# A gated scan with layer norms and a quantised product: x's transposes by DMA in place of TensorE

## The chip, the cores and the metric

The kernel runs on one core of a Trainium2 chip. The metric is the device time of one execution, in microseconds, as a median over runs. Before the change it is 1510.19 us, over 3 runs from 1505.89 to 1510.85.

## What is computed

Two sequences of 8192 tokens with 512 features go through two blocks with a residual each. All arithmetic is to float32 accuracy:

```python
n = layernorm(x)                        # over the 512 features
z = sigmoid(n @ Wz + bz)                # Wz: 512 x 512 (a fast and a slow half)
h_tilde = n @ Wh + bh
h = scan(1 - z, z * h_tilde)            # h[t] = (1-z[t]) h[t-1] + z[t] h_tilde[t]
y = sigmoid(h @ Wg + bg) * h
x = x + layernorm(y)
t = layernorm(x) @ H                    # H: Hadamard 512 x 512
s = max(|t|) / 7 per token
out = x + layernorm(clip(round(t / s), -8, 7) * s @ ternary(weight).T)
```

## The kernel before

The work is cut into tiles of 128 tokens by 512 features. Four tiles are a chunk, the two sequences take turns chunk by chunk, and eight tiles are one turn of the hardware loop (`BODY`). There are 128 tiles. The program is a software pipeline written by hand: each engine runs slots s = -5 to 142, and in slot s it works on several tiles at once, each at another stage. The lags are constants (`XN = TX = 4`: in slot s, x of tile s+4 is normalised and transposed; `QV = TT = -11`: the quantisation of tile s-11; `SUM = -13`: the last sum of tile s-13). The order of the instructions in a slot is the order in each engine's `slot` function, the engines run in order, and semaphores connect them. The slots up to 23 and the last ones are unrolled, those between run in a hardware loop of eight slots.

A slot in the middle, engine by engine:

- TensorE: the ternary product of a tile (bankF), transposes of y (bankY), transposes of the butterflies (`t_transposed`, bankT), ten of twelve passes of the z product (bankZ), the Hadamard product (bankK, eight short passes), the last two z passes, the h product (bankH, twelve), **four float32 transposes of normalised x into bankA** (`x_transposed`), four bfloat16 transposes of the levels q into bankT (`levels_transposed`), and the gate product (bankG, twelve). The z, h and gate products have three passes per block: operands are split into float16 halves, hi x hi, hi x lo, lo x hi. The products work feature-major and take a whole chunk of 512 tokens as moving operand, so the z product of a chunk's first slot needs x of all its four tiles.
- ScalarE: gate (L449), xn, the normalised x (`norm_x`, L456), tT_hi (`t_hi`, L463), z (L469), q_plus_magic (`levels`, L483), 1-z (L475), q (L488), tn (`norm_t`, L497), **xT_hi, the high half of transposed x (`x_hi`, L505), read from bankA**, qT (L513), ffn_normed (L519), h_hi (`state_hi`, L526).
- VectorE: ffn_out (L708), statistics of y and of ffn_out, tT_lo (`t_lo`, L724), four aggregations (`batch`, L740), h_lo (`state_lo`, L697), absmax of bankK (`levels_max`, L745), q_scale and q_inverse (L751, L756), y (L719), the sum with y (L761), statistics of x (L777), the last sum (L702), z times h (L782), statistics of the sum (L769), the scan (L789), **xT_lo, the low half of x (`x_lo`, L796)**. In the first slots (s from -3 to -1) x_lo runs one slot late.
- GpSimd: the small chain from variances to 1/std (L341 to L352), then two butterfly stages of the Hadamard transform (L359, L360, L366, L367), which take tn of ScalarE.
- SyncE: gives out all loads of x (1 MB for eight tiles' half, two of them per turn) and all stores (256 KB per tile). A store waits for the tile's last sum; a load waits until the four stores ahead in its place of the ring of 32 tiles have landed. Before the change its program is a loop of its own, not tied to slots.

At the start the weights are loaded, scaled and split by ScalarE and VectorE between the slots of the first tiles (the functions named `ahead`, which run ahead of a slot's own work).

Of the kernel before, what the change touches and what calls it, by code (L numbers as in the profile page):

```python
# [19 lines left out]
F32 = mybir.dt.float32  # L20
F16 = mybir.dt.float16
# [33 lines left out]
def sandwich(nc, x, W_zf, b_zf, W_hf, b_hf, W_zs, b_zs, W_hs, b_hs, W_g, b_g, weight, had, out):  # L55
# [57 lines left out]
    with ExitStack() as ctx:  # L113
# [20 lines left out]
        xn = sb("xn", [P, 2, D], F32)  # L134
        xT_hi = sb("xT_hi", [P, 2, NB, D], F16)
        xT_lo = sb("xT_lo", [P, 2, NB, D], F16)
# [90 lines left out]
        xn_ready, xT_ps, xT_hi_ready, xT_ready = sem("xn_ready"), sem("xT_ps"), sem("xT_hi_ready"), sem("xT_ready")  # L227
# [36 lines left out]
        def _(sp):  # L264
            steps = N // BODY
# [5 lines left out]
            def load(step, place, c):  # L271

                if isinstance(step, int):
                    src, dst = x_p[c, step, :, :, :], ring[:, place, c, :, :]
                else:
                    src = x_p[c, bass.ds(step, 1), :, :, :].rearrange("a p i d -> (a p) i d")
                    dst = ring[:, bass.ds(place, 1), c, :, :].rearrange("p a i d -> p (a i) d")
                sp.dma_start(dst, src).then_inc(x_in[c], 16)

            def store(step, place, c):  # L280

                for i in range(NB):
                    sp.wait_ge(out_ready, step * BODY + (c * NB + i + 1))
                    if isinstance(step, int):
                        dst, src = out_p[c, step, i, :, :], ring[:, place, c, i, :]
                    else:
                        dst = out_p[c, bass.ds(step, 1), i, :, :].rearrange("a p d -> (a p) d")
                        src = ring[:, bass.ds(place, 1), c, i, :].rearrange("p a d -> p (a d)")
                    sp.dma_start(dst, src).then_inc(stored[i], 16)
                for i in range(NB):  # L290
                    sp.wait_ge(stored[i], step * (16 * B) + 16 * (c + 1))

            for step in range(held):
                for c in range(B):

                    if (step, c) == (0, 1):
                        sp.wait_ge(got_h, 32)
                    if (step, c) == (1, 0):
                        sp.wait_ge(got_g, 16)
                    if step:  # L300
                        sp.wait_ge(x_in[c], 16 * step)
                    load(step, step, c)
            with sp.Fori(0, steps // held - 1) as turn:
                with sp.Fori(0, held) as place:
                    for c in range(B):
                        store(turn * held + place, place, c)
                        sp.wait_ge(x_in[c], (turn * held + place) * 16 + 16 * held)
                        load(turn * held + place + held, place, c)
            for step in range(steps - held, steps):
                for c in range(B):  # L310
                    store(step, step % held, c)
# [62 lines left out]
        def _(act):  # L374
# [77 lines left out]
            def norm_x(k, kj, b, bj):  # L452
                stats(b)
                if after(k, 2):
                    act.wait_ge(xT_ps, k - 1)
                nc.scalar.activation(xn[:, kj % 2, :], x_tile(k), ACT.Identity,  # L456
# [43 lines left out]
            def x_hi(k, kj):  # L500
                c, i = kj // NB, kj % NB
                act.wait_ge(xT_ps, k + 1)
                if after(k, BODY):
                    act.wait_ge(h_ps, chunk_end(k, kj) - BODY)
                nc.scalar.activation(xT_hi[:, c, :, i * P:(i + 1) * P],  # L505
# [23 lines left out]
            def slot(s, j):  # L529
# [18 lines left out]
                if active(s + TT):  # L548
                    t_hi(s + TT, (j + TT) % BODY)
# [545 lines left out]
```

## Time and profile before

| | before |
|---|---|
| median of 3 runs | 1510.19 us |
| the profiled execution's span | 1507.0 us |
| TensorE busy | 1420.0 us (94%) |
| VectorE busy | 1358.2 us (90%) |
| ScalarE busy | 1004.5 us (67%) |
| GpSimd busy | 847.3 us (56%) |
| TensorE clock granted, mean | 0.991 |
| moved by DMA | 72.65 MB, 48 GB/s |

"Busy" is the time in which an engine has at least one instruction in work. Neighbouring instructions overlap by some hundredths of a microsecond in the records, and matmuls by more, so the step from one start to the next tells what an instruction holds its engine for. A row of the timeline gives start, length, engine, line, operation, what is written from what, and in brackets the idle time of the engine just ahead and what ended it.

### The profile page before, as it was taken

How to read it: one execution, taken by the hardware profiler on the slowest of the kernel's cores; microseconds unless marked ns; L12 is line 12 of the kernel's file. 1: busy time of each engine (PE TensorE's matmuls, PEld its weight loads, DVE VectorE, ACT ScalarE, POOL GpSimd, SP SyncE). 2: the span in 40 equal slices, each digit the busy share in tenths (PEclk: the TensorE clock that was granted, in tenths of full speed). 3: DMA queues.
4: the chain of work that ended last, by engine and by line, in shares of the span. 5: the costliest groups of instructions: out<-in, count | busy, mean ns of one | idle time of the engine just before them, and what ended most of it. 6: DMA issues, size and time to landing. Idle time of an engine off the chain costs nothing.

```text
span 1507.0 us, 29290 instructions
## 1 busy us (share of the span) xinstructions
PE 1420.0 (94%) x8115; PEld 768.4 (51%) x8237; DVE 1358.2 (90%) x3034; ACT 1004.5 (67%) x1566; POOL 847.3 (56%) x1646
## 2 busy tenths in 40 slices
PE   3999999999999999999999999999999999999975
PEld 1455555555555555555555555555555555554432
DVE  6778999999999999999999999999999999998875
ACT  3556776767767676676767667676776767666564
POOL 3335565555656555565655656565565656556433
PEclk9999999999999999999999999999999999999997
DMA  9000011111111111111111110111111010000001
GB/s 315 29 1 2 21 57 50 57 50 50 36 41 56 49 56 50 50 31 46 56 49 49 56 50 29 48 56 49 50 56 50 28 49 28 21 22 29 22 36 49
DMA packets 39053, 72.65 MB, mean 48 GB/s; under 512 B 2716, under 2 KB 5160, under 8 KB 38952
## 3 DMA queue, kind: packets, MB, share of 16 engines
q1 hardware_dynamic: 35328, 67.12, 12.4%
q10 hardware_dynamic: 3624, 4.53, 1.0%
q14 instruction: 80, 0.66, 0.2%
q8 instruction: 21, 0.34, 0.1%
HBM read 38.08 MB, written 33.55 MB: 48 GB/s over the span
## 4 chain that ended last, share of the span: by engine, by line
PE 42%; POOL 22%; issue 19%; DVE 12%; ACT 3%; POOLq 1%; DVEq 1%; DMA 1%; ACTq 0%
PE bankZ L928 12%; PE bankH L928 11%; PE bankG L928 8%; POOL rsqrt L343 4%; POOL butterfly L360 3%; POOL butterfly L367 3%; POOL butterfly L359 3%; PE bankT L886 3%; PE bankF L944 3%; POOL minus_mean_rstd L348 2%; POOL var_eps L341 2%; DVE bn_stats L729 2%; DVE ffn_out L708 2%; DVE bn_stats L712 2%; DVE mean_var L740 2%
## 5 line engine op out<-in xcount | busy, mean ns | idle before, releaser
L469 ACT ACTIVATE z<-bankZ,z_bias,z_scale 128x512 f32<-128x512 f32 x128 | 99.5, 777 | 297.9 <-PE bankZ L928 297.8
L341 POOL TENSOR_TENSOR var_eps<-mean_var,eps 128x4 f32<-128x4 f32 (+2 forms) x146 | 71.0, 486 | 376.0 <-DVE mean_var L740 375.7
L359 POOL TENSOR_TENSOR butterfly<-tn 128x256 f32<-128x256 f32 x118 | 85.8, 727 | 211.3 <-ACT tn L497 211.3
L928 PE MATMUL bankZ<-xT_hi,wz_hi 128*128 128x512 f16 x512 | 195.8, 382 | 5.1 <-DVE xT_lo L796 5.1
L928 PE MATMUL bankZ<-xT_lo,wz_hi 128*128 128x512 f16 x512 | 195.8, 382 | 0.0
L928 PE MATMUL bankZ<-xT_hi,wz_lo 128*128 128x512 f16 x512 | 195.6, 382 | 0.0
L928 PE MATMUL bankH<-xT_hi,wh_hi 128*128 128x512 f16 x512 | 194.2, 379 | 0.0
L928 PE MATMUL bankG<-h_lo,wg_hi 128*128 128x512 f16 x512 | 194.1, 379 | 0.0
L928 PE MATMUL bankH<-xT_hi,wh_lo 128*128 128x512 f16 x512 | 194.1, 379 | 0.0
L928 PE MATMUL bankG<-h_hi,wg_hi 128*128 128x512 f16 x512 | 194.1, 379 | 0.0
L928 PE MATMUL bankG<-h_hi,wg_lo 128*128 128x512 f16 x512 | 194.1, 379 | 0.0
L928 PE MATMUL bankH<-xT_lo,wh_hi 128*128 128x512 f16 x512 | 194.1, 379 | 0.0
L789 DVE TENSOR_TENSOR_SCAN h_scaled<-one_minus_z,h_scaled,z_times_h 128x512 f32<-128x512 f32 x120 | 185.6, 1546 | 0.1
L366 POOL TENSOR_TENSOR butterfly<-butterfly 128x256 f32<-128x256 f32 x118 | 171.7, 1455 | 10.2 <-POOL butterfly L360 1.9
L526 ACT ACTIVATE h_hi<-h_scaled 128x512 f16<-128x512 f32 x128 | 80.8, 631 | 120.9 <-DVE h_scaled L789 120.9
L343 POOL TENSOR_TENSOR rsqrt<-var_eps,minus_half 128x4 f32<-128x4 f32 (+2 forms) x146 | 138.5, 949 | 11.4
L745 DVE TENSOR_REDUCE absmax<-bankK 128x1 f32<-128x512 f32 x128 | 88.4, 690 | 48.8 <-PE bankK L1000 42.5
L708 DVE TENSOR_TENSOR ffn_out<-bankF,w_row 128x512 f32<-128x512 f32 x128 | 88.5, 691 | 28.0 <-PE bankF L944 17.4
L944 PE MATMUL bankF<-ternary,qT 128*128 128x512 bf16 x391 | 106.9, 383 | 7.2 <-ACT qT L513 0.7
L497 ACT ACTIVATE tn<-x_ring,minus_mean_rstd,rstd 128x512 f32 (+1 forms) x128 | 103.2, 806 | 13.0 <-POOL minus_mean_rstd L352 13.0
L761 DVE SCALAR_TENSOR_TENSOR x_ring<-bankY,rstd,x_ring 128x512 f32 (+1 forms) x128 | 95.5, 746 | 16.0 <-POOL rstd L345 15.7
L519 ACT ACTIVATE ffn_normed<-ffn_out,minus_mean_rstd,rstd 128x512 f32<-128x512 f32 x128 | 104.5, 817 | 5.8 <-POOL minus_mean_rstd L352 5.8
(157 smaller groups left out, 3474.4 us busy)
## 6 DMA issues: line engine op xcount, KB each, us to landing
x_ring<-in_x SPq DMA_DIRECT2D x32, 1024.0 KB, 5.4
out_dram<-x_ring SPq DMA_DIRECT2D x128, 256.0 KB, 2.0
raw_g<-in_W_g ACTq DMA_DIRECT2D x1, 1024.0 KB, 10.0
y<-in_weight ACTq DMA_DIRECT2D x1, 1024.0 KB, 5.0
y<-in_W_zf ACTq DMA_DIRECT2D x1, 512.0 KB, 7.3
y<-in_W_zs ACTq DMA_DIRECT2D x1, 512.0 KB, 8.2
y<-in_W_hf ACTq DMA_DIRECT2D x1, 512.0 KB, 9.1
y<-in_W_hs ACTq DMA_DIRECT2D x1, 512.0 KB, 10.1
```

The costliest lines, as they stand in the source:

```text
L341: gp.tensor_tensor(ve[:, cols_], var, eps4[:, cols_], ALU.add).then_inc(pool, 1)
L343: gp.tensor_tensor(rt[:, cols_], ve[:, cols_], mhalf[:, cols_], ALU.pow).then_inc(pool, 1)
L359: gp.tensor_tensor(u1[:, 0:D // 2], lo, hi, ALU.add)
L366: gp.tensor_tensor(v2[:, :, 0, :], v1[:, :, 0, :], v1[:, :, 1, :], ALU.add)
L469: nc.scalar.activation(z_sb[:, :], pZ[:, :], ACT.Sigmoid, bias=z_bias[:, 0, b:b + 1], scale=z_scale[:, 0, b:b + 1]).then_inc(z_ready, 1)
L497: nc.scalar.activation(tn[:, :], x_tile(k), ACT.Identity, bias=nb[:, bj, 2:3], scale=rs[:, bj, 2:3]).then_inc(tn_ready, 1)
L519: nc.scalar.activation(fn[:, :], fb[:, :], ACT.Identity, bias=nb[:, bj, 3:4], scale=rs[:, bj, 3:4]).then_inc(fn_ready, 1)
L708: v.tensor_tensor(fb[:, :], pF[:, :], w_row[:, :], ALU.mult).then_inc(f_ready, 1)
L761: v.scalar_tensor_tensor(x_tile(k), pY[:, :], rs[:, bj, 1:2], x_tile(k), ALU.mult, ALU.add).then_inc(t_ready, 1)
L789: v.tensor_tensor_scan(hs[:, c, b, :], a_sb[:, :], zh_sb[:, :], 0.0 if first else hs[:, c, b, D - 1:D], ALU.mult, ALU.add).then_inc(h_read ...
L928: last = nc.tensor.matmul(ps[:, :], *operands[n], start=n == 0, stop=n == 3 * NB - 1)
L944: last = nc.tensor.matmul(pF[:, :], qT[:, p, b * P:(b + 1) * P], tern[:, b, :], start=b == 0, stop=b == NB - 1)
```

## The change

Normalised x is no longer transposed by TensorE. ScalarE writes it, token-major, into the PSUM bank (bankA, or bankK for tiles 1 and 3) in which the transposes used to arrive. ScalarE rounds it to a float16 high half in a new tile of SBUF, `x_split`, VectorE subtracts for the low half beside it, and one transposing DMA per tile, given out by SyncE, writes both halves (128 x 1024 float16, 256 KB) into `xT`. The z product waits for the DMAs' semaphore instead of VectorE's. The transposes `x_transposed` leave TensorE's slot. On ScalarE the high half moves from behind tn to behind tT_hi. On VectorE the low half moves from behind the scan to behind h_lo, ahead of absmax, and the extra lag in the first slots is gone. SyncE's program is written out slot by slot, with the transpose of tile s+4, then the store of tile s-13, and every fourth slot the wait for the stores and the next load; the first loads are spread over the first slots.

The core of the diff:

```diff
@@ tiles
-        xn = sb("xn", [P, 2, D], F32)
-        xT_hi = sb("xT_hi", [P, 2, NB, D], F16)
-        xT_lo = sb("xT_lo", [P, 2, NB, D], F16)
+        xs = sb("x_split", [P, 2, 2, D], F16)
+        xT = sb("xT", [P, 2, 2, NB, D], F16)
@@ SyncE
+            def store(k):
+
+                step, c, i = k // BODY, k % BODY // NB, k % NB
+                sp.wait_ge(out_ready, k + 1)
+                sp.dma_start(out_p[c, step, i, :, :], ring[:, step % held, c, i, :]).then_inc(stored[i], 16)
...
+            def refill(step, c):
+
+                all_stored(step, c)
+                sp.wait_ge(x_in[c], (step + held) * 16)
+                load(step + held, c)
+
+            def x_transposed(k, kj):
+
+                c, i = kj // NB, kj % NB
+                sp.wait_ge(xs_ready, k + 1)
+                if after(k, 1):
+                    sp.wait_ge(xT_in, k * 16)
+                if after(k, BODY):
+                    sp.wait_ge(h_ps, chunk_end(k, kj) - BODY)
+                dst = xT[:, c, :, :, i * P:(i + 1) * P].rearrange("p h b t -> p (h b) t")
+                src = xs[:, kj % 2, :, :].rearrange("p h d -> p (h d)")
+                sp.dma_start_transpose(dst, src).then_inc(xT_in, 16)
+
+            def slot(s):
+                if active(s + TX):
+                    x_transposed(s + TX, (s + TX) % BODY)
+                k = s + (SUM_END if ending(s) else SUM)
+                if left(k, SUM) if ending(s) else active(k):
+                    store(k)
+                    step, c = (k - 1) // BODY, (k - 1) % BODY // NB
+                    if k % NB == 0 and k > 0 and step + held < N // BODY:
+                        refill(step, c)
...
+            def first_loads(s):
+
+                if s == FIRST:
+                    load(0, 0)
+                    sp.wait_ge(got_h, 32)
+                    load(0, 1)
+                if s in range(-3, -3 + 4 * (held - 1), 2):
+                    step, c = 1 + (s + 3) // 4, (s + 3) % 4 // 2
...
+            for s in range(FIRST, LAST + 1):
+                first_loads(s)
+                slot(s)
@@ ScalarE
             def norm_x(k, kj, b, bj):
                 stats(b)
-                if after(k, 2):
-                    act.wait_ge(xT_ps, k - 1)
-                nc.scalar.activation(xn[:, kj % 2, :], x_tile(k), ACT.Identity,
+                if isinstance(k, int) and 2 <= k < 5:
+                    act.wait_ge(xs_ready, k - 1)
+                elif after(k, 5):
+                    act.wait_ge(xs_ready, k)
+                nc.scalar.activation((pK if early(k) else pA)[:, :], x_tile(k), ACT.Identity,
                                      bias=nb[:, bj, 0:1], scale=rs[:, bj, 0:1]).then_inc(xn_ready, 1)
...
             def x_hi(k, kj):
-                c, i = kj // NB, kj % NB
-                act.wait_ge(xT_ps, k + 1)
-                if after(k, BODY):
-                    act.wait_ge(h_ps, chunk_end(k, kj) - BODY)
-                nc.scalar.activation(xT_hi[:, c, :, i * P:(i + 1) * P],
-                                     (pK if early(k) else pA)[:, :].rearrange("p (b t) -> p b t", b=NB), ACT.Copy)\
-                    .then_inc(xT_hi_ready, 1)
+                act.wait_ge(xn_ready, k + 1)
+                if after(k, 2):
+                    act.wait_ge(xT_in, (k - 1) * 16)
+                nc.scalar.activation(xs[:, kj % 2, 0, :], (pK if early(k) else pA)[:, :], ACT.Copy)\
+                    .then_inc(xs_hi_ready, 1)
...
                 if active(s + TT):
                     t_hi(s + TT, (j + TT) % BODY)
+                if active(s + TX):
+                    x_hi(s + TX, (j + TX) % BODY)
                 if active(s):
                     z_sigmoid(s, j % NB)
...
-                if active(s + TX):
-                    x_hi(s + TX, (j + TX) % BODY)
@@ VectorE
             def x_lo(k, kj):
-                c, i = kj // NB, kj % NB
-                ve_.wait_ge(xT_hi_ready, k + 1)
-                v.tensor_tensor(xT_lo[:, c, :, i * P:(i + 1) * P],
-                                (pK if early(k) else pA)[:, :].rearrange("p (b t) -> p b t", b=NB),
-                                xT_hi[:, c, :, i * P:(i + 1) * P], ALU.subtract).then_inc(xT_ready, 1)
+                ve_.wait_ge(xs_hi_ready, k + 1)
+                v.tensor_tensor(xs[:, kj % 2, 1, :], (pK if early(k) else pA)[:, :], xs[:, kj % 2, 0, :],
+                                ALU.subtract).then_inc(xs_ready, 1)
...
                     state_lo(s + HL, (j + HL) % BODY)
+                if active(s + TX):
+                    x_lo(s + TX, (j + TX) % BODY)
                 if active(s + QV):
                     levels_max(s + QV)
...
                     scan(s, j // NB, j % NB)
-
-                if isinstance(s, int) and -3 <= s < 0:
-                    x_lo(s + TX - 1, (j + TX - 1) % BODY)
-                if not isinstance(s, int) or -1 <= s < N - TX:
-                    x_lo(s + TX, (j + TX) % BODY)
@@ TensorE
                     if passes.start == 0:
-                        pe.wait_ge(xT_ready, chunk_end(s, j))
+                        pe.wait_ge(xT_in, chunk_end(s, j) * 16)
...
                     hadamard_product(s, j)
                     z_product(s, j, slice(10, 3 * NB))
                     h_product(s, j)
-                    x_transposed(s, j)
```

## Rows read from the trace of the kernel before

**Rows 1.** Windows: a middle slot and a late one; busy us (x instructions) of each engine.
```profile
core 0: us, PE busy (x) PEld busy (x) DVE busy (x) ACT busy (x) POOL busy (x), PEclk, DMA share, GB/s
688.59:699.59 11.00, 10.78 (x63) 5.92 (x64) 10.40 (x24) 7.63 (x13) 6.56 (x13) 1.00 0.06 24
1368.43:1379.55 11.12, 10.54 (x61) 5.41 (x61) 9.59 (x21) 7.01 (x12) 6.55 (x14) 1.00 0.06 24
```

**Rows 2.** Waits of the whole span: total us, times, longest us.
```profile
POOL butterfly L359 <- ACT tn L497: 211.3, 118, 2.1
...
DVE absmax L745 <- PE bankK L1000: 42.5, 103, 0.5
```

**Rows 3.** Timeline of ScalarE in that middle slot: start, length, what.
```profile
689.32 0.60 ACT L463 ACTIVATE tT_hi<-bankT 128x512 f16<-128x512 f32 x1
...
692.36 0.78 ACT L469 ACTIVATE z<-bankZ,z_bias,z_scale 128x512 f32<-128x512 f32 x1 [2.44 <-PE bankZ L928]
693.04 0.78 ACT L483 ACTIVATE q_plus_magic<-bankK,magic,q_inverse 128x512 f32<-128x512 f32 x1
...
694.38 0.71 ACT L488 ACTIVATE q<-q_plus_magic,magic 128x512 bf16<-128x512 f32 x1
694.99 0.80 ACT L497 ACTIVATE tn<-x_ring,minus_mean_rstd,rstd 128x512 f32 x1
```

**Rows 4.** Timeline of VectorE in the same slot.
```profile
689.95 0.69 DVE L724 TENSOR_TENSOR tT_lo<-bankT,tT_hi 128x512 f16<-128x512 f32 x1
...
690.86 0.66 DVE L697 SCALAR_TENSOR_TENSOR h_lo<-h_scaled,h_hi 128x512 f16<-128x512 f32 x1
691.92 0.69 DVE L745 TENSOR_REDUCE absmax<-bankK 128x1 f32<-128x512 f32 x1 [0.41 <-PE bankK L1000]
...
692.84 0.16 DVE L756 RECIPROCAL q_inverse<-q_scale 128x1 f32<-128x1 f32 x1
...
696.74 1.62 DVE L789 TENSOR_TENSOR_SCAN h_scaled<-one_minus_z,h_scaled,z_times_h 128x512 f32<-128x512 f32 x1
698.28 0.66 DVE L796 TENSOR_TENSOR xT_lo<-bankA,xT_hi 128x512 f16<-128x512 f32 x1
699.06 0.69 DVE L708 TENSOR_TENSOR ffn_out<-bankF,w_row 128x512 f32<-128x512 f32 x1
```

**Rows 5.** Timeline of GpSimd in the same slot.
```profile
695.87 0.73 POOL L359 TENSOR_TENSOR butterfly<-tn 128x256 f32<-128x256 f32 x1 [1.86 <-ACT tn L497]
...
697.36 1.52 POOL L366 TENSOR_TENSOR butterfly<-butterfly 128x256 f32<-128x256 f32 x1
698.84 0.72 POOL L367 TENSOR_TENSOR butterfly<-butterfly 128x256 f32<-128x256 f32 x1
```

**Rows 6.** Timeline of TensorE in the same slot, transposes into bankA and bankT.
```profile
694.74 0.60 PE L886 MATMUL bankA<-ident,xn 128*128 128x128 f32 x4
695.18 0.39 PE L1027 MATMUL bankT<-ident,q 128*128 128x128 bf16 x4
...
699.62 0.66 PE L886 MATMUL bankT<-ident,butterfly 128*128 128x128 f32 x4 [0.16 <-POOL butterfly L367]
```

**Rows 7.** DMA issues: queue, KB each, median us from issue to landing.
```profile
x_ring<-in_x SPq DMA_DIRECT2D x32, 1024.0 KB, 5.4
out_dram<-x_ring SPq DMA_DIRECT2D x128, 256.0 KB, 2.0
...
y<-in_W_hs ACTq DMA_DIRECT2D x1, 512.0 KB, 10.1
```

**Rows 8.** Timelines of VectorE, ScalarE and TensorE at the start.
```profile
19.96 0.18 DVE L740 BATCH_NORM_AGGREGATE mean_var<-bn_stats 128x2 f32<-128x6 f32 x1
...
20.28 0.69 DVE L777 BATCH_NORM_STATS2 bn_stats<-x_ring 128x6 f32<-128x512 f32 x1
...
22.02 0.81 ACT L456 ACTIVATE xn<-x_ring,minus_mean_rstd,rstd 128x512 f32<-128x512 f32 x1
22.74 0.58 ACT L505 ACTIVATE xT_hi<-bankK 128x512 f16<-128x512 f32 x1
...
34.17 0.58 PE L928 MATMUL bankZ<-xT_hi,wz_hi 128*128 128x512 f16 x1 [2.50 <-DVE xT_lo L796]
```

More of the change, by code:

```diff
@@ L226, in sandwich @@
         pool = sem("pool_stats")
-        xn_ready, xT_ps, xT_hi_ready, xT_ready = sem("xn_ready"), sem("xT_ps"), sem("xT_hi_ready"), sem("xT_ready")
+        xn_ready, xs_hi_ready, xs_ready, xT_in = sem("xn_ready"), sem("xs_hi_ready"), sem("xs_ready"), sem("xT_in")
         z_ps, h_ps = sem("z_ps"), sem("h_ps")
@@ L264, in _ @@
         def _(sp):
-            steps = N // BODY
             held = RING // BODY
@@ L269, in _ @@
             out_p = out.rearrange("b (m i p) d -> b m i p d", i=NB, p=P)
[L271 to L289, printed above, removed]
+            def load(step, c):
+                sp.dma_start(ring[:, step % held, c, :, :], x_p[c, step, :, :, :]).then_inc(x_in[c], 16)
@@ L290, in store, with all_stored @@
+            def store(k):
+                step, c, i = k // BODY, k % BODY // NB, k % NB
+                sp.wait_ge(out_ready, k + 1)
+                sp.dma_start(out_p[c, step, i, :, :], ring[:, step % held, c, i, :]).then_inc(stored[i], 16)
+            def all_stored(step, c):
                 for i in range(NB):
                     sp.wait_ge(stored[i], step * (16 * B) + 16 * (c + 1))
[L293 to L297, printed above, removed]
+            def refill(step, c):
+                all_stored(step, c)
+                sp.wait_ge(x_in[c], (step + held) * 16)
+                load(step + held, c)
@@ L298, in _ @@
                     if (step, c) == (1, 0):
                         sp.wait_ge(got_g, 16)
[L300 to L308, printed above, removed]
@@ L309, in _ @@
-            for step in range(steps - held, steps):
-                for c in range(B):
-                    store(step, step % held, c)
+                    sp.wait_ge(x_in[c], 16 * step)
+                    load(step, c)
+            for s in range(FIRST, LAST + 1):
+                first_loads(s)
+                slot(s)
+            for c in range(B):
+                all_stored(N // BODY - 1, c)
         @block.gpsimd
@@ L975, in z_product @@
                     if passes.start == 0:
-                        pe.wait_ge(xT_ready, chunk_end(s, j))
+                        pe.wait_ge(xT_in, chunk_end(s, j) * 16)
                         if after(s, 1):
                             pe.wait_ge(a_ready, s)
-                    three(pZ, wz_hi, wz_lo, xT_hi[:, j // NB, :, :], xT_lo[:, j // NB, :, :], block_of(j), z_ps,
+                    three(pZ, wz_hi, wz_lo, xT[:, j // NB, 0, :, :], xT[:, j // NB, 1, :, :], block_of(j), z_ps,
                           passes)
@@ L1008, in h_product @@
                         pe.wait_ge(weights, 2)
-                    three(pH, wh_hi, wh_lo, xT_hi[:, j // NB, :, :], xT_lo[:, j // NB, :, :], block_of(j), h_ps)
-            def x_transposed(s, j):
-                if active(s + TX):
-                    k = s + TX
-                    pe.wait_ge(xn_ready, k + 1)
-                    if isinstance(k, int) and 2 <= k < 4:
-                        pe.wait_ge(xT_ready, k - 1)
-                    elif after(k, 4):
-                        pe.wait_ge(xT_ready, k)
-                    transposes(pK if early(k) else pA, xn[:, (j + TX) % 2, :], xT_ps)
+                    three(pH, wh_hi, wh_lo, xT[:, j // NB, 0, :, :], xT[:, j // NB, 1, :, :], block_of(j), h_ps)
             def levels_transposed(k):
```

## Prediction

> **What bounds the kernel now.** I read the windows first. A slot in the middle (one tile enters, one leaves) lasts 11.00 us, with TensorE busy for 10.78 and VectorE for 10.40 of it [rows 1]. That looks like a TensorE bound, but the second window says otherwise. It is a late slot in which no x is normalised, transposed or split any more; TensorE has less to do (10.54), VectorE 9.59, and the slot is longer, 11.12 us. So taking x's transposes off TensorE doesn't by itself shorten a slot.
>
> The waits name the loop [rows 2]: GpSimd's first butterfly waits for ScalarE's tn 118 times (211.3 us), and VectorE's absmax waits for TensorE's bankK (42.5 us, 0.41 a time). The timelines of one slot close it. TensorE transposes the butterflies into bankT at 688.63 and at once after their end; ScalarE takes tT_hi at 689.32 and ends 689.92; VectorE starts tT_lo at 689.95; h_lo runs from 690.86 to 691.52, absmax from 691.92, q_inverse ends 693.00; ScalarE starts q_plus_magic at 693.04, and goes on without a gap (1-z, q) to tn, 694.99 to 695.79; GpSimd starts L359 at 695.87 and ends L367 at 699.56; TensorE starts the next bankT at 699.62 after a wait of 0.16 (its weight load waited longer) [rows 3 to 6]. Nearly every link starts within 0.1 us of the end of the one before. Only one stretch of this branch has play, from h_lo to absmax (0.41). The other branch, bankT, the z product, z at 692.36, q_plus_magic 0.68 later, arrives at 693.04 as well: the two branches tie. TensorE's "busy" contains overlaps, and its free time is the wait for the butterflies.
>
> Inside GpSimd's part L366 takes 1.52 us where L359 and L367, of the same size, take 0.73 and 0.72; it overlaps VectorE's scan (696.74 to 698.36). What counts is the distance from tn to the scan, 0.87 us from L359 to the scan here [rows 4, 5].
>
> **Part 1, TensorE loses four float32 transposes per tile.** They start at 694.74; the bfloat16 transposes of q follow at 695.18, so they hold the engine 0.44 us [rows 6]. 128 tiles make 56 us of engine time. But q ends at 694.38 + 0.71 = 695.09 [rows 3], and its transposes can't start earlier than that, so TensorE only exchanges 0.44 us of work for a wait on q of about the same length (0.35 at least); the 0.09 left ends in the wait for the butterflies. Gain per middle slot: 0. What is late next is q, then the butterflies; if my loop were wrong, the gain would be up to 0.44 a slot.
>
> **Part 2, ScalarE.** xn now goes to a PSUM bank, no row shows such a write; the nearest are xn-like activations of 0.80 us (tn) and the same operations reading PSUM, 0.78 (z) [rows 3]: 0 to -0.03, and 0.03 the other way. I take 0: tT_hi waits for bankT, not for xn. The high half moves from behind tn to behind tT_hi, into the 2.44 us in which ScalarE waits for the z product: with 0.6 us of work it is hidden, and would only cost if that gap fell under 0.6. qT and ffn_normed come about 0.5 us earlier, but their users run in the next slot: 0.
>
> **Part 3, VectorE, the low half moved.** It left a place where it cost nothing: it ended at 698.94 and VectorE then waited for TensorE until 699.06 [rows 4]. It goes between h_lo and absmax, on the loop. Its operands (one PSUM, one float16, float16 out) are those of tT_lo, 0.69 us, and its own old row has 0.66. Neighbouring VectorE instructions start about 0.06 us before the end of the one ahead, so it holds the engine 0.60 to 0.62. h_lo at 690.86 + 0.60 = 691.46, plus 0.60 gives absmax at 692.06 to 692.10 where it was 691.92. The gap of 0.41 hides most of it; 0.14 to 0.18 are left. I take 0.14, by the shorter step, which is what h_lo's like shows. Bounds: 0 (absmax still waits for bankK) to 0.25. q_inverse, q_plus_magic, q, tn and the butterflies all follow by the same 0.14, and so does the scan, so that their distance stays 0.87 and L366 keeps its 1.52. TensorE's q transposes also start 0.14 later. Next bankT: 11.14 after the last. This holds for the slots with a steady beat and a tile of x, about 108 of 128: 108 x 0.14 = 15.1 us. In the last slots there is no x and nothing changes.
>
> **Part 4, the DMA transpose, and the queue of SyncE.** It is issued when the low half ends, about 3.5 us into a slot, and is first needed when the z product of a new chunk of four tiles starts, 0.5 us into the next slot for the last tile of the chunk: 11.14 + 0.5 - 3.5 = 8.1 us of room once in four slots, more for the other three tiles. The trace of before has no transposing DMA. The nearest rows: a store of the same 256 KB lands in 2.0 us, a load of four times the bytes in 5.4, and the slowest of the weight loads in 10.1 [rows 7]. I take 4 us, nearer to the store, whose bytes it has, with both ends kept: hidden in the middle, and 2.0 us over the room at the upper end. SyncE gives it out in order: behind it stand the store of the tile that leaves (waits for the last sum, some 3 us later), and every fourth slot the wait for all stores and the 1 MB load. With 2.0 for the store and 5.4 for the load, the load is over about when the next transpose starts, and that slot is not one that feeds a chunk's start at once: 0. Each transpose also waits for the one before, harmless below 11 us.
>
> By the Trainium skill ("Advanced Engine Details and Errata", X-Bar Transpose) transposing DMAs are as fast as regular ones; no run here shows it yet, and by it 2.0 us would stand for my 4. The skill's "VectorE: DVE Perf Modes", The three transpose paths, gives 1309 ns for one 128x128 block by DMA against 390 on TensorE; if eight blocks add up, that is an estimate of 10.5 us, the second rival below. That 390 ns of the Trainium skill is above the 0.11 us that a block costs here (0.44 for four), so such single figures needn't add up.
>
> **Part 5, the start.** Before, the low half ran one slot late there. VectorE ended its statistics at about 20.14 and at once went on (x's next statistics at 20.28) to weight work. Now tile 1's low half stands ahead of that and waits for GpSimd and xn (22.02), the high half (22.74, 0.58) and itself (0.66): VectorE is free again at 24.0, where before it was at 20.28: 3.7 us, of which the 0.6 of the old low half come back. So 3.1 us, and again for tile 2: 6.2 us. Then 4 us for the DMA before the z product, which now starts at 34.17 [rows 8]: +10.2. The first four slots are short and TensorE runs through them without waits, so it gets back 4 x 0.44 = 1.8. Start: +8.4 (bounds +2, if the two waits overlap with weights that come late, and +15).
>
> **Sum.** 15.1 + 8.4 = 23.5 us. Against the profiled span of 1507.0: 1530.5. The median of the timed runs is 1510.2, 3.2 us above the span; 1510.2 + 23.5 = 1533.7. The case's own range, with 0.03 to 0.25 a slot (3 to 27) and the start from 2 to 15, less likely both at one end: 1517 to 1550.
>
> **Rivals.** (a) TensorE is the bound after all, the faster side: the 0.44 us come through in every slot where the freed engine starts the gate product earlier, because q's transposes wait less than I say. Price 108 x 0.44 = -47.5, with the start 1510.2 - 47.5 + 8.4 = 1471. It decides if q arrives before the h product ends. For it: 10.78 of 11.00. Against: the 11.12 us slot without x, q's end at 695.09. Chance 0.12.
> (b) The DMA is slower than its room: a transpose of 10.1 us misses the z product by 2.0 at each of 31 chunk starts, 62 us, and 6 more at the start: 1533.7 + 68 = 1602; from 11 us on, every slot is as long as the transpose. It decides at 8.1 us. For it: an unknown operation with small pieces. Against: the store's 2.0. (The 10.5 us estimated from the Trainium skill's page "VectorE: DVE Perf Modes", The three transpose paths, is this case: 2.4 us over the room.) Chance 0.20, of which 0.07 lies above 1600.
> (c) The move is hidden and the start loses little: absmax goes on waiting for bankK, since VectorE starts its slot earlier than before, and the DMA lands in 2 us. 0 + 2 us: 1512. Chance 0.13.
> The change could also fail to do what it says, by the transposes on TensorE merely being replaced by other work there; the code shows none, so it has no share.
>
> **How the numbers follow.** The forecast has 0.55: 1533.7. About 0.3% (4.5 us) can be told from no change by a measurement. Faster 0.12 (a), same 0.13 (c), slower 0.75. Range: from (c) and the small end of the forecast through (b) up to 1600, leaving out (a) and the extreme of (b), 0.19: 1508 to 1600.
>
> **What would show it.** Right: slots of 11.14 us, absmax waiting for nothing on TensorE (the 42.5 us near 0), TensorE waiting 0.4 to 0.5 us for q, GpSimd's L366 still 1.52, the first z product at 42 to 46 us. Part 4 right: transposes landing in 2 to 8 us and no wait of the z product for a DMA. Wrong: a slot under 11.00, or the z product waiting on the DMA every fourth slot.

## The result, and the profile after

The changed kernel takes 1532.03 us (4 runs, 1530.03 to 1534.62), against 1509.10 for the kernel before, measured beside it (4 runs, 1505.89 to 1510.85): 1.0152 times as long, 95% interval 1.0134 to 1.0171. The forecast was 1533.7, range 1508 to 1600.

The page of the changed kernel: busy time, and two rows of the DMA issues (columns as in [rows 7]).

```profile
PE 1383.0 (90%) x7603; PEld 701.5 (46%) x7725; DVE 1353.1 (88%) x3034; ACT 1013.8 (66%) x1566; POOL 853.9 (56%) x1646
...
out_dram<-x_ring SPq DMA_DIRECT2D x128, 256.0 KB, 2.0
xT<-x_split SPq DMA_TRANSPOSE x128, 3.0
```

TensorE lost 37 us of busy time (1420.0 to 1383.0), and the span grew by 25.8. A transposing DMA lands 3.0 us after its issue (median), against 2.0 for a store of the same size.

The windows, one middle slot from z to z (columns as in [rows 1]), and then the waits of the whole span.

```profile
696.71:707.81 11.10, 10.52 (x60) 5.40 (x60) 10.33 (x24) 7.73 (x12) 6.66 (x13) 1.00 0.46 142
```

```profile
POOL butterfly L377 <- ACT tn L517: 217.7, 118, 2.2
...
PEld bankT L1030 <- ACT q L508: 103.2, 117, 1.5
...
PE bankT L1030 <- ACT q L508: 45.8, 117, 1.0
...
PE bankZ L941 <- DMA xT<-x_split: 18.7, 2, 15.4
...
DVE absmax L763 <- PE bankK L1009: 5.9, 3, 3.4
```

The slot is 11.10 us where it was 11.00 [rows 1]. The 103 waits of absmax for the Hadamard product (42.5 us [rows 2]) are gone; the three that are left (5.9 us) lie outside the middle, and the kernel before has such three as well (5.7 us). TensorE waits for q in 117 slots, 103.2 us for the weight loads and 45.8 for the matmuls: there the time of the transposes went. The z product waits for a DMA twice, at the first two chunks (15.4 us at 42.8, 3.4 at 72.1), and never in the middle. The butterflies still wait for tn.

The timelines of that slot: VectorE, ScalarE, GpSimd and TensorE.

```profile
697.29 0.16 DVE L774 RECIPROCAL q_inverse<-q_scale 128x1 f32<-128x1 f32 x1
...
701.19 1.63 DVE L807 TENSOR_TENSOR_SCAN h_scaled<-one_minus_z,h_scaled,z_times_h 128x512 f32<-128x512 f32 x1
703.49 0.69 DVE L726 TENSOR_TENSOR ffn_out<-bankF,w_row 128x512 f32<-128x512 f32 x1 [0.67 <-PE bankF L957]
...
706.31 0.66 DVE L715 SCALAR_TENSOR_TENSOR h_lo<-h_scaled,h_hi 128x512 f16<-128x512 f32 x1
706.89 0.68 DVE L813 TENSOR_TENSOR x_split<-bankA,x_split 128x512 f16<-128x512 f32 x1
707.49 0.68 DVE L763 TENSOR_REDUCE absmax<-bankK 128x1 f32<-128x512 f32 x1
```

```profile
696.71 0.78 ACT L489 ACTIVATE z<-bankZ,z_bias,z_scale 128x512 f32<-128x512 f32 x1 [1.95 <-PE bankZ L941]
697.49 0.78 ACT L503 ACTIVATE q_plus_magic<-bankK,magic,q_inverse 128x512 f32<-128x512 f32 x1
...
699.44 0.80 ACT L517 ACTIVATE tn<-x_ring,minus_mean_rstd,rstd 128x512 f32 x1
...
704.77 0.60 ACT L483 ACTIVATE tT_hi<-bankT 128x512 f16<-128x512 f32 x1
...
707.81 0.78 ACT L489 ACTIVATE z<-bankZ,z_bias,z_scale 128x512 f32<-128x512 f32 x1 [1.95 <-PE bankZ L941]
```

```profile
700.32 0.73 POOL L377 TENSOR_TENSOR butterfly<-tn 128x256 f32<-128x256 f32 x1 [1.86 <-ACT tn L517]
...
701.82 1.52 POOL L384 TENSOR_TENSOR butterfly<-butterfly 128x256 f32<-128x256 f32 x1
703.30 0.73 POOL L385 TENSOR_TENSOR butterfly<-butterfly 128x256 f32<-128x256 f32 x1
```

```profile
699.60 0.40 PE L1030 MATMUL bankT<-ident,q 128*128 128x128 bf16 x4 [0.34 <-ACT q L508]
...
704.08 0.66 PE L899 MATMUL bankT<-ident,butterfly 128*128 128x128 f32 x4 [0.20 <-POOL butterfly L385]
```

h_lo starts at 706.31, the low half at 706.89, absmax at 707.49, with no gap between them. q_inverse ends at 697.45 and q_plus_magic starts at 697.49, 0.78 after z, where it was 0.68 [rows 3]. From there on the distances are those of before: tn to the first butterfly 0.88, first butterfly to scan 0.87, L384 1.52 like L366 [rows 5].

**Where the time went,** by the starts of ScalarE's z, after and before: the first comes 8.2 us later (47.77 for 39.54), the 17th 9.0 us later (194.86 for 185.86), the 121st 24.2 (1355.30 for 1331.09), the last 24.6; the 1.2 us up to the 25.8 of the span come behind it. So the start costs 9.0 and the 104 slots of the middle 15.2. These 15.2 are of two kinds. All slots are 0.10 longer: 10.6. The rest, 4.6, lies in 12 slots, one in eight, which last 11.26 to 11.75 us where they lasted 11.07 to 11.11.

The 9.0 of the start hold for this one execution. Over 71 to 78 us, at the second chunk's z product, TensorE's granted clock was 0.51 on average, the lower of its two levels. In run 4 below, whose start has the same instructions, it was 1.00 over 70.5 to 77.5, and the 17th z came at 191.44 instead of 194.86, 3.4 us earlier. So executions scatter at the start by some 3 us.

One of the 12 long slots, ScalarE and VectorE:

```profile
640.91 0.78 ACT L489 ACTIVATE z<-bankZ,z_bias,z_scale 128x512 f32<-128x512 f32 x1 [1.87 <-PE bankZ L941]
641.97 0.78 ACT L503 ACTIVATE q_plus_magic<-bankK,magic,q_inverse 128x512 f32<-128x512 f32 x1 [0.28 <-DVE q_inverse L774]
...
652.30 0.78 ACT L489 ACTIVATE z<-bankZ,z_bias,z_scale 128x512 f32<-128x512 f32 x1 [1.95 <-PE bankZ L941]
```

```profile
634.29 1.63 DVE L807 TENSOR_TENSOR_SCAN h_scaled<-one_minus_z,h_scaled,z_times_h 128x512 f32<-128x512 f32 x1
636.92 0.69 DVE L726 TENSOR_TENSOR ffn_out<-bankF,w_row 128x512 f32<-128x512 f32 x1 [1.00 <-PE bankF L957]
```

z at 640.91 and the next at 652.30: 11.39. VectorE's scan ends at 635.92, and ffn_out starts 1.00 us later, where it is 0.67 in the common slot though the product it needs comes at the same place. It is the place where VectorE jumps back in its loop. VectorE is then late at h_lo and absmax, and q_plus_magic waits for q_inverse.

### The profile page after: what moved, and what is told of

It is laid out like the page before. It is cut to its first block, busy times and chain, and to the rows that moved or that the text cites. A ratio compares the mean times of both kernels' runs of the same rounds, so it can differ in the third digit from the quotient of the medians.

```text
span 1532.8 us, 27879 instructions
## 1 busy us (share of the span) xinstructions
PE 1383.0 (90%) x7603; PEld 701.5 (46%) x7725; DVE 1353.1 (88%) x3034; ACT 1013.8 (66%) x1566; POOL 853.9 (56%) x1646
## 4 chain that ended last, share of the span: by engine, by line
PE 29%; issue 22%; POOL 21%; DVE 16%; ACT 9%; DMA 1%; POOLq 1%; DVEq 1%; ACTq 0%
PE bankZ L941 11%; PE bankH L941 10%; DVE h_scaled L807 6%; POOL rsqrt L361 4%; POOL butterfly L378 3%; POOL butterfly L385 3%; POOL butterfly L377 3%; DVE z_times_h L800 3%; PE bankT L899 3%; POOL minus_mean_rstd L366 3%; ACT gate L467 2%; ACT bankA L476 2%; POOL var_eps L359 2%; ACT tT_hi L483 2%; DVE mean_var L758 2%
## 5 line engine op out<-in xcount | busy, mean ns | idle before, releaser
L941 PE MATMUL bankZ<-xT,wz_hi 128*128 128x512 f16 x1024 | 327.2, 383 | 20.1 <-DMA xT<-x_split 18.7
L941 PE MATMUL bankH<-xT,wh_hi 128*128 128x512 f16 x1024 | 305.0, 379 | 0.0
L941 PE MATMUL bankZ<-xT,wz_lo 128*128 128x512 f16 x512 | 195.8, 382 | 0.0
L941 PE MATMUL bankH<-xT,wh_lo 128*128 128x512 f16 x512 | 194.0, 379 | 0.0
L807 DVE TENSOR_TENSOR_SCAN h_scaled<-one_minus_z,h_scaled,z_times_h 128x512 f32<-128x512 f32 x120 | 189.7, 1580 | 0.1
L384 POOL TENSOR_TENSOR butterfly<-butterfly 128x256 f32<-128x256 f32 x118 | 172.5, 1462 | 10.2 <-POOL butterfly L378 1.9
L941 PEld LDWEIGHTS bankH<-xT,wh_hi 128*128 128x128 f16 x1024 | 100.3, 98 | 121.4 <-issue 1.0
L941 PEld LDWEIGHTS bankZ<-xT,wz_hi 128*128 128x128 f16 x1024 | 100.7, 99 | 102.2 <-issue 20.9
L503 ACT ACTIVATE q_plus_magic<-bankK,magic,q_inverse 128x512 f32<-128x512 f32 x128 | 99.5, 777 | 13.5 <-DVE q_inverse L774 13.5
```

Source lines behind the costliest of these rows:

```text
L384: gp.tensor_tensor(v2[:, :, 0, :], v1[:, :, 0, :], v1[:, :, 1, :], ALU.add)
L503: nc.scalar.activation(qv[:, :], pK[:, :], ACT.Identity, bias=magic[:, 0:1], scale=qi[:, kj:kj + 1]).then_inc(qv_ready, 1)
L807: v.tensor_tensor_scan(hs[:, c, b, :], a_sb[:, :], zh_sb[:, :], 0.0 if first else hs[:, c, b, D - 1:D], ALU.mult, ALU.add).then_inc(h_read ...
L941: last = nc.tensor.matmul(ps[:, :], *operands[n], start=n == 0, stop=n == 3 * NB - 1)
```

## Experiments

Each was run beside the kernel before; ratios are to that. Medians of the kernel before were 1507.75, 1507.74 and 1510.78 us in the three groups. Mean slots are over the 104 slots from the 17th z to the 121st.

**1. The low half behind q_inverse.**

```diff
-                if active(s + TX):
-                    x_lo(s + TX, (j + TX) % BODY)
                 if active(s + QV):
                     levels_max(s + QV)
                     levels_scale(s + QV)
                     levels_inverse(s + QV, (j + QV) % BODY)
+                if active(s + TX):
+                    x_lo(s + TX, (j + TX) % BODY)
```

> The changed kernel, with x's low half on VectorE moved from ahead of absmax to behind q_inverse, nothing else. Theory A (the step of the prediction: the low half costs because absmax, and so q_inverse, q_plus_magic and tn come later): absmax goes back to 3.33 us into the slot and waits for bankK, q_plus_magic to 4.44, and the slot to 11.00; with 108 slots about 11 us less than the changed kernel, 1521. Theory R (a ring: end of the scan, h_hi, gate, xn, tT_hi on ScalarE, tT_lo, h_lo, absmax up to the scan on VectorE; the low half is inside the ring at either place): the slot stays at 11.10 though absmax waits again; 1530 to 1534.

Measured: 1539.60 us, ratio 1.0214 (1.0199 to 1.0228); the common slot is 11.21. Neither theory. The slot at VectorE's jump takes 11.25 to 11.32 and the one ahead of it up to 11.58, mean 11.239. VectorE and GpSimd of one common slot:

```profile
700.18 0.69 DVE L763 TENSOR_REDUCE absmax<-bankK 128x1 f32<-128x512 f32 x1 [0.41 <-PE bankK L1013]
...
701.17 0.67 DVE L813 TENSOR_TENSOR x_split<-bankA,x_split 128x512 f16<-128x512 f32 x1
...
705.56 1.27 DVE L807 TENSOR_TENSOR_SCAN h_scaled<-one_minus_z,h_scaled,z_times_h 128x512 f32<-128x512 f32 x1
```

```profile
704.13 0.83 POOL L377 TENSOR_TENSOR butterfly<-tn 128x256 f32<-128x256 f32 x1 [2.23 <-ACT tn L517]
...
705.73 1.62 POOL L384 TENSOR_TENSOR butterfly<-butterfly 128x256 f32<-128x256 f32 x1
707.31 0.72 POOL L385 TENSOR_TENSOR butterfly<-butterfly 128x256 f32<-128x256 f32 x1
```

Theory A's first half holds: absmax waits for bankK again (0.41), and q_plus_magic follows z by 0.68. But the low half now pushes the scan alone, and not tn. The scan starts 1.43 us after the first butterfly and no longer 0.87; the first butterfly takes 0.83 for 0.73, the third 1.62 for 1.52, and the chain of four runs 3.90 for 3.71. Those 0.19 us account for 11.21 against 11.00. The ring of theory R isn't what ended last here, for absmax still has a wait of 0.41 ahead of it.

**2. The low half behind the scan,** its old place.

```diff
-                if active(s + TX):
-                    x_lo(s + TX, (j + TX) % BODY)
                 if active(s + QV):
                     levels_max(s + QV)
...
                 if active(s):
                     scan(s, j // NB, j % NB)
+                if active(s + TX):
+                    x_lo(s + TX, (j + TX) % BODY)
```

> The changed kernel, with x's low half moved back behind the scan, so that the DMA for the last tile of a chunk starts about 10.4 us into the slot and is needed at 11.5. A transpose lands in 3.0 us. Both A and R: slots of 11.00, but the z product of every chunk waits for the DMA, by about 1.9 us, in some 28 chunks: 1532 - 11 - 6 (what the loop's back-edge costs VectorE) + 53 = 1568. Rival (the room doesn't matter, the wait for q or the butterflies hides the DMA): about 1515.

Measured: 1587.67, 1603.72, 1625.31 and 1628.38 us, median 1614.51; the ratio 1.0583 (1.0526 to 1.0639) is that of the two shorter ones, mean 1595.7. The mean granted clock was 0.977, 0.974, 0.962 and 0.961 in that order: the longer ones lost more of the clock. The trace is of the one of 1625.31 us, so what the clock costs below is more than in the two shorter ones. Three slots of four take 11.00 to 11.08, the fourth in general 14.6 to 15.1 (two take 13.0, two over 16), mean 11.951. Timeline of TensorE at a chunk's start, and windows over the same place:

```profile
628.57 0.60 PE L941 MATMUL bankZ<-xT,wz_hi 128*128 128x512 f16 x2 [1.79 <-DMA xT<-x_split]
...
633.09 0.38 PE L941 MATMUL bankZ<-xT,wz_lo 128*128 128x512 f16 x1
```

```profile
608.00:618.80 10.80, 10.32 (x60) 5.29 (x59) 10.19 (x24) 7.49 (x12) 6.46 (x13) 1.00 0.44 139
...
628.50:633.50 5.00, 4.93 (x21) 2.19 (x22) 0.94 (x2) 0.00 (x0) 2.22 (x6) 0.66 0.02 6
```

The z product starts 1.96 us late, as worked out from the 3.0 of the DMA (1.9). What nobody expected is the rest: after that wait TensorE's granted clock is 0.66 on average over 628.5 to 633.5, and the matmuls come 0.43 us apart instead of 0.215, the step of the half clock, for about eight of them, so that the z product takes 4.9 us for 3.2: another 1.7 us. A DMA that is late by 2 us costs 3.6 there. That is so in 24 of the 26 waits in the middle; the other two, of the same length (1.86 and 1.80), were followed by no half clock, and their slots take 13.0, 2.0 more.

**3. The low half behind the scan, and x one slot ahead.** On top of run 2:

```diff
-BNX, XN, TX = 5, 4, 4
+BNX, XN, TX = 6, 5, 5
-        return isinstance(k, int) and k in (1, 3)
+        return isinstance(k, int) and k in (1, 3, 5)
-                if isinstance(k, int) and 2 <= k < 5:
+                if isinstance(k, int) and 2 <= k < 6:
-                elif after(k, 5):
+                elif after(k, 6):
```

> As the run with the low half behind the scan, but x is normalised, split and transposed one slot earlier, so the DMA has a slot of room again. A and R: slots of 11.00 and no wait for the DMA: 1532 - 11 - 6 = 1515, which would be the time of before plus the longer start. Rival (the DMAs' own traffic, or ScalarE's writes to PSUM, slow the slot): it stays at 11.10, 1526.

Measured: 1513.00 us, ratio 1.0034 (1.0019 to 1.0048). Slots 11.00, mean 11.010 (before 11.012); the 17th z comes 3.3 us later than before, and the last z 3.2. The span is 5.6 us longer; the other 2.3 lie behind the last z. Windows of one slot:

```profile
700.00:711.00 11.00, 10.52 (x61) 5.39 (x61) 10.49 (x25) 7.62 (x13) 6.70 (x13) 1.00 0.19 48
```

So the DMA, its traffic and ScalarE's writes to PSUM cost the middle nothing, and taking the transposes off TensorE (10.52 busy for 10.78) brings nothing. All of the change's price in the middle is the new place of the low half.

**4. VectorE written out for all slots,** in the changed kernel.

```diff
-            run(ve_, slot, ahead)
+            for s in range(FIRST, LAST + 1):
+                ahead(s)
+                slot(s, s % BODY)
```

> The changed kernel with VectorE's program written out for all slots instead of a hardware loop of eight; the other engines keep their loops. In the changed kernel one slot in eight takes 11.4 to 11.75 us instead of 11.10, before it took 11.09 instead of 11.00. Theory: in that slot VectorE's jump back lies between the scan and ffn_out, h_lo starts 0.2 us late, and with the low half there is no free time ahead of absmax to take it up. Then these slots shrink to about 11.2, 13 x 0.4 = 5 us, 1527. Rival (the jump of ScalarE or TensorE makes the slot long): they stay, 1532.

Measured: 1527.38 us, ratio 1.0130 (1.0115 to 1.0144), against the changed kernel's 1.0152 (1.0134 to 1.0171): the intervals overlap, so the verdict rests on the slots. The one in eight takes 11.25 to 11.27, the others 11.10, mean 11.118 for 11.158: 4.2 us in 104 slots, by VectorE's jump. 0.16 of a long slot's excess is left; that it belongs to the other engines' jumps was not tested in this order.

**5. tn ahead of 1-z, in the kernel before.** The same edit stands in runs 6 and 7.

```diff
-                if active(s):
-                    one_minus_z(s, j % NB)
                 if active(s + QV):
                     levels_16(s + QV)
                 if active(s + TN):
                     norm_t(s + TN, s, j)
+                if active(s):
+                    one_minus_z(s, j % NB)
```

> The kernel before, with tn on ScalarE ahead of 1-z (the order z, q_plus_magic, q, tn, 1-z), nothing else. Theory (the slot of before is the chain z, q_plus_magic, 1-z, q, tn, butterflies, bankT, z product): tn starts 0.6 us earlier, the butterflies too, with up to 0.13 given back where the scan falls on another butterfly; the slot falls to about 10.6, where TensorE's own work (11.00 less its waits of 0.4) and VectorE's (11.00 less 0.41 ahead of absmax) stand: 1510 - 110 x 0.4 = 1466. Rival (TensorE busy 10.78 of 11.00 is the bound): slots of 10.9 or more, 1500 to 1510.

Measured: 1484.52 us, ratio 0.9846 (0.9828 to 0.9865). Slots 10.62 to 11.21, mean 10.836. The chain over tn and the butterflies did set the slot: TensorE has the same work and the slot is shorter. It fell by 0.18 on average, not by 0.4: there are slots of 10.6, but others of 11.0 and 11.15 stand between them, and what sets those wasn't followed up. (In the longer ones VectorE waits 0.28 for GpSimd's rstd ahead of the sum with y, and the first butterfly takes 0.98.)

**6. tn ahead of 1-z, in the changed kernel.**

> The changed kernel, with tn on ScalarE ahead of 1-z. Theory R (a ring of ScalarE and VectorE that holds the low half): the slot stays at 11.1, 1528 to 1534, and TensorE waits elsewhere. Theory A (only the chain over tn and the butterflies sets the slot): it falls by 0.5 to 10.6, 1477.

Measured: 1497.33 us, ratio 0.9925 (0.9909 to 0.9942). Slots 10.74 and 10.83, and one in eight 11.39; mean 10.863. Theory R as stated is refuted: the slot fell by 0.3. But A's 10.6 isn't reached either. VectorE and ScalarE:

```profile
685.61 1.27 DVE L807 TENSOR_TENSOR_SCAN h_scaled<-one_minus_z,h_scaled,z_times_h 128x512 f32<-128x512 f32 x1
...
689.47 0.69 DVE L742 TENSOR_TENSOR tT_lo<-bankT,tT_hi 128x512 f16<-128x512 f32 x1 [0.18 <-ACT tT_hi L483]
...
690.95 0.68 DVE L813 TENSOR_TENSOR x_split<-bankA,x_split 128x512 f16<-128x512 f32 x1
691.55 0.68 DVE L763 TENSOR_REDUCE absmax<-bankK 128x1 f32<-128x512 f32 x1
```

```profile
686.91 0.63 ACT L544 ACTIVATE h_hi<-h_scaled 128x512 f16<-128x512 f32 x1 [0.92 <-DVE h_scaled L807]
...
688.11 0.77 ACT L476 ACTIVATE bankA<-x_ring,minus_mean_rstd,rstd 128x512 f32 x1
688.84 0.60 ACT L483 ACTIVATE tT_hi<-bankT 128x512 f16<-128x512 f32 x1
```

The ring exists: scan's end (686.88), h_hi 686.91, gate, xn 688.11, tT_hi 688.84, tT_lo 689.47, h_lo, low half, absmax 691.55, and from absmax the same distance as before to the next scan. Its sum is the slot, about 10.75. My 11.10 for it contained a scan of 1.63 us (1.62 in [rows 4]), and here the scan takes 1.27. The ten scans that overlap no butterfly take 1.22 to 1.29 in every trace, so 1.27 is about its own length, and the 0.35 belong to where it falls on the butterflies. In the changed kernel chain and ring are nearly the same length: tT_lo's two conditions, tT_hi and VectorE's instruction ahead of it, end within 0.01 us of each other.

**7. tn ahead of 1-z, with x one slot ahead and the low half behind the scan** (runs 3 and 5 together).

> The changed kernel with x one slot ahead and its low half behind the scan, and with tn ahead of 1-z. TensorE's own work without the transposes is about 10.15 us a slot, VectorE's 10.3, the ring of ScalarE and VectorE without the low half 10.6. Theory R: 10.6 a slot, about 1470 with the longer start, no faster than the same reordering of the kernel before. Rival (TensorE bounds that reordered kernel): 10.3 a slot, 1440, and the transposing DMA pays after all.

Measured: 1478.82 us, ratio 0.9805 (0.9788 to 0.9822), mean slot 10.740. Against run 5 (1484.52, ratio 0.9846) the transposing DMA with x one slot ahead is worth some 6 us, although the first z comes 4.0 us later. Its slots are 10.64 to 10.74 and one in eight 11.15; run 5's 11.0 slots are gone. Neither the 10.3 of the rival, nor "no faster than run 5".

**8. and 9. The DMA twice, and three times,** each after the one before has landed.

```diff
+                for r in range(1):
+                    sp.dma_start_transpose(dst, src).then_inc(xT_again, 16)
+                    sp.wait_ge(xT_again, (1 * k + r + 1) * 16)
                 sp.dma_start_transpose(dst, src).then_inc(xT_in, 16)
```

(`range(2)` and `2 * k` in the second.)

> The changed kernel with each transposing DMA given out twice, the second when the first has landed, so that a tile's transpose takes 6.1 us instead of 3.0. If the room is 8.0 us as worked out, the middle slots stay at 11.10 and only the start gets 3 us longer: 1535. Rival (the DMA is already late, or its traffic slows the engines): over 1545.

Measured: 1545.17 us, ratio 1.0250 (1.0233 to 1.0267). The middle slots stay at 11.10, mean 11.169 for 11.158, and no z product waits there, so 6 us fit. But the 17th z comes 8.7 us after the changed kernel's and not 3: at the start many slots are only 5 to 8 us long, and the first two chunk starts wait longer (19.8 us for 15.4, and 8.8 for 3.4).

> The changed kernel with each transposing DMA given out three times in a row, each after the one before has landed, so that a transpose takes about 9.1 us. The room at a chunk's start is 8.0 us, so the z product of every chunk in the middle should wait about 1.0 us; its matmuls fall to half the clock after a wait of 1.8 us in the run with the low half behind the scan, and if they do here, 1.7 us come on top. 28 chunks x 1.0 to 2.7, and 12 to 18 at the start: 1572 to 1626. If the room were larger than worked out, the middle slots stay at 11.10 and the total at about 1550.

Measured: 1622.53 us (2 runs), ratio 1.0747 (1.0721 to 1.0774). The waits of TensorE for the DMA, whole span:

```profile
PE bankZ L945 <- DMA xT<-x_split: 105.2, 32, 31.6
```

32 waits, one per chunk; in the middle the fourth slots take 12.4 to 13.5 us, some more, instead of 11.1, 43 us in 104 slots. So 9 us don't fit and the room lies between 6 and 9. The shorter of the waits there, 1.1 us, leave 9.1 - 1.1 = 8.0 of room, the figure that was worked out; every second chunk waits 2.1 to 2.2, and why wasn't followed up. The start costs 44 us more than the changed kernel's, where 12 to 18 were expected: with three DMAs in a row, the short slots wait for them.

This run also corrects run 2. TensorE and its window behind one of the longer waits:

```profile
513.87 0.61 PE L945 MATMUL bankZ<-xT,wz_hi 128*128 128x512 f16 x2 [2.09 <-DMA xT<-x_split]
...
513.87:518.87 5.00, 5.00 (x30) 2.52 (x31) 3.34 (x8) 1.76 (x3) 2.23 (x6) 1.00 0.27 52
```

The clock stayed at its upper level. Of eleven waits of 2.1 to 2.2 us in the middle only two (at 419.8 and 791.6) were followed by matmuls at the half clock, and of those of 1.0 to 1.6 none; the slot then takes 13.4, 2.3 more, and not 3.6. So the length of the wait alone doesn't decide it. What else does, these runs don't show.

**10. The old lag of the low half in the slots before 0.**

```diff
-                if active(s + TX):
+                if active(s + TX) and not (isinstance(s, int) and s < 0):
                     x_lo(s + TX, (j + TX) % BODY)
...
                     scan(s, j // NB, j % NB)
+                if isinstance(s, int) and -3 <= s < 0:
+                    x_lo(s + TX - 1, (j + TX - 1) % BODY)
+                if isinstance(s, int) and s == -1:
+                    x_lo(s + TX, (j + TX) % BODY)
```

> The changed kernel with the old place of x's low half in the slots before 0 only: behind the slot's other work and one slot late. The prediction's step for the start (VectorE waits for xn and the high half twice, 3.1 us each, before it goes on with the weights): the first z product comes 6 us earlier and the total is 1526. Rival (the start is longer by the DMA and by loads alone): 1532.

Measured: 1529.16 us, ratio 1.0128 (1.0111 to 1.0145), whose interval overlaps the changed kernel's. In the traces the first z comes 2.0 us earlier and the 17th 3.2. Of these 3.2 only the 2.0 can be put down to the edit: the rest arises where the second chunk's z product ran at a granted clock of 0.76 (69.5 to 76.5 us) for 0.51 in the changed kernel, and run 4 reaches the 17th z as early (191.44 for 191.67) without this edit. That is a third of what was expected. SyncE's issues in the changed kernel and here (start and time until the last of the merged ones is out):

```profile
34.12 0.57 SPq L271 DMA_DIRECT2D x_ring<-in_x  x1
39.60 1.24 SPq L300 DMA_TRANSPOSE xT<-x_split  x1
```

```profile
33.46 0.57 SPq L271 DMA_DIRECT2D x_ring<-in_x  x1
35.42 6.20 SPq L300 DMA_TRANSPOSE xT<-x_split  x2
```

The fourth tile's low half ends at 34.48 for 39.57 in the changed kernel, 5.1 us earlier, but its z product starts at 40.46 for 42.78, only 2.3 earlier. The transpose is issued at 35.42, when the third tile's has landed, and then runs beside the 1 MB load given out at 33.46; its user starts 5.0 us later. In the changed kernel that load (34.12, 5.5 us to land) is about over when the transpose (39.60) is issued, and its user starts 3.2 us later. That the load is what slows it was not tested by itself.

**11. and 12. Run 7 with VectorE, and with all engines, written out.**

> The run with x one slot ahead and tn ahead of 1-z, with VectorE written out for all slots. One slot in eight takes 11.15 there against 10.64 to 10.74. If VectorE's jump makes it long, it shrinks to about 10.8 and the total by 13 x 0.35 = 4.5 us to 1474; if ScalarE's or TensorE's jump, 1479.

> The same with every engine written out for all slots. If jumps alone lengthen one slot in eight, all slots take 10.64 to 10.74: 13 x 0.45 = 6 us less than with loops, 1473. If a longer program costs time of its own (more instructions fetched), it comes back as slots of uneven length, 1479 or more.

Measured: 1468.47 us, ratio 0.9721 (0.9704 to 0.9739), and 1467.75 us, ratio 0.9725 (0.9707 to 0.9742): the same. Both beat the kernel before and the changed one. Of the 104 slots 103 take 10.63 to 10.65 in either, so VectorE's jump is the whole of it. It was worth 10 us and not 4.5, because the one in eight shrinks by 0.5 and the three slots after the jump (10.72 to 10.74 in run 7) shrink too. Windows and waits of run 12, middle:

```profile
633.32:643.96 10.64, 10.35 (x60) 5.48 (x60) 10.05 (x24) 7.75 (x13) 6.79 (x13) 1.00 0.43 135
```

```profile
POOL butterfly L376 <- ACT tn L516: 139.6, 103, 1.4
...
PEld bankT L898 <- POOL butterfly L384: 49.2, 103, 0.8
```

The butterflies wait for tn and TensorE for the butterflies in every slot: the same chain sets it, 0.36 us shorter. The first butterfly starts 3.00 us after z instead of 3.51 (that is tn moved), and the four take 3.85 instead of 3.69.

## Why the prediction was right, point by point

**What bounds the slot: right.** The freed 0.44 us of TensorE became a wait for q: 40.4 us of its matmuls' waits in 200 to 1350 us, 0.39 a slot, where 0.4 to 0.5 were forecast (the weight loads, which come ahead, wait 91.0), with little of it before. Run 3 shows the gain of part 1 alone: 11.010 for 11.012, nothing. Rival (a) falls with it. Run 5 shows the bound from the other side.

**Part 2, ScalarE, at 0: right,** by run 3. The write to bankA takes 0.77 us, where xn took 0.80.

**Part 3, the low half: right in the mechanism, mis-sized, and one item missed.** The step was 0.14 a common slot; it measured 0.10: the two steps up to absmax are 0.58 and 0.60 and not 0.60 and 0.60, and absmax to q_inverse's end is 1.06 and not 1.08. And I had looked only at a common slot. The free 0.41 ahead of absmax had also taken up VectorE's late start after its jump once in eight slots; with the low half in it, that came through, 4.6 us in the middle. 10.6 + 4.6 = 15.2 against 15.1 forecast: the sum agrees by luck, because two errors cancel. Run 1 adds that "the low half anywhere behind q_inverse" would not have been the cure that this step suggests: the distance between scan and butterflies counts as well.

**Part 4, the DMA: right in the middle.** It took 3.0 us against 4 taken and 8.1 of room; runs 8 and 9 bracket the room (6 fits, 9 doesn't). By the Trainium skill ("Advanced Engine Details and Errata", X-Bar Transpose) a transposing DMA is as fast as a regular one: here it is 3.0 against the store's 2.0, so half as long again. The estimate of 10.5 us from the 1309 ns of the Trainium skill ("VectorE: DVE Perf Modes", The three transpose paths) is wrong for one DMA of eight blocks; the time doesn't add up by blocks. The price that I gave rival (b) took no account of the clock, though: 2.0 us of lateness cost 3.6 in most chunks of run 2's trace, and 2.1 to 2.2 cost 2.3 in run 9.

**Part 5, the start: right in the sum, half right in the parts, and in part by luck.** Forecast 8.4, measured 9.0 in an execution where another could have given 3 less (run 4). The first z product starts at 42.78, in the 42 to 46 that were named. The last low half of the first chunk came 5.6 us later (39.57 for 34.02) where 6.2 were forecast, and the DMA took 3.2 for 4. The 1.8 us which TensorE should have given back in the short slots did not show: the third z is 9.8 us late and the first 8.2. The forecast named no wait at the second chunk, where the z product waited 3.4 us for its DMA; before, it waited 2.6 for the low half there. Run 10 moves the low halves back, and only 2.0 of the 6 us return at the first z: VectorE's two waits are not all of the step.

## What to carry to other kernels

An engine that is busy for 98% of a slot need not be its bound; look for a stretch in which it has less to do and see whether that is shorter, and follow the waits round until the chain closes. A free time ahead of an instruction on the closed chain is cover for more than the common case, so before filling it look at the slots that are longer than the others. When work moves to a DMA, the step that feeds it must come early, and the slot that it is fed in may cost more than the work that was saved. Giving it a pipeline stage of its own cost the middle nothing here (run 3), and paid once the chain that set the slot had been shortened (run 7).

## What the runs showed of the hardware

- TensorE can fall to the half clock after a wait of about 2 us for a DMA: steps of 0.43 us instead of 0.215, granted clock 0.66 on average over the next 5 us, 1.7 us lost (24 of 26 waits of run 2's trace, most of them 1.8 to 2.2 us). It need not: in run 9 nine of eleven waits of 2.1 to 2.2 us left it at 1.00.
- Where a scan on VectorE overlaps the adds on GpSimd, one or both take longer, and by how much depends on the distance of their starts. At 0.87 us from the first butterfly the scan takes 1.63 (1.22 to 1.29 with no butterfly beside it), the third butterfly 1.52 instead of 0.73 and the chain of four 3.71; at 1.43 us the scan takes 1.27, the third butterfly 1.62 and the chain 3.90 (changed kernel and run 1).
- VectorE's jump back in a loop of eight slots leaves it about 0.33 us longer idle (1.00 for 0.67, in the slot shown). In the kernel before, with 0.41 of slack, that slot is only 0.1 longer than the others; writing the loop out was worth 10 us of 1479 in run 11.
- A transposing DMA of 128 x 1024 float16 within SBUF lands in 3.0 us, SyncE's queue is busy with it for 1.24, and it leaves the middle slots' length alone (run 3; given out twice as well, run 8).
